# A linear-attention and ternary feed-forward block: per-part weight scales through TensorE, and norm rows in the first feed-forward tile

### What is the reference?

```python
x = L0_attn_x                                   # (4, 2048, 512)
xn = layernorm(x)                               # no weights, eps 1e-5
# attention, 16 heads of 32, 64 random features
q, k, v = split(xn @ w_qkv.T)                   # w_qkv (1536, 512)
feature(z) = exp(z @ rf.T / 8 - norm(z))        # rf (64, 32)
kv = sum_n feature(k)[n] * v[n]; normalizer = feature(q) . sum_n feature(k)
s = (feature(q) @ kv / (normalizer + 1e-6)) @ w_out.T + b_out
# feed-forward with ternary weights; gamma = mean|W| + 1e-6
tern(W) = sign(W) * min(round(|W / gamma|), 1)
h = gelu(xn @ tern(W_fc).T)                     # W_fc (2048, 512)
g = silu((layernorm(h) * ln_w + ln_b) @ tern(W_proj).T)
return x + s * g
```

### What does the change do?

- The K part of `w_qkv` is loaded ahead of the small tensors. K, V and Q, `w_out`, the random features and `ln_w` each get a scale of their own, in three steps: K alone, then V and the random features, then the rest. VectorE finds a maximum per partition, TensorE transposes it into one row, VectorE reduces the row, and a matmul with ones spreads it to all partitions. GpSimd's partition reduction is gone.
- ScalarE makes the high part of K in two halves before the first tile, that of V in setup tile 0 and those of Q and `w_out` in tile 1. The low parts follow on VectorE at the same places. The value projection takes the low part of its weights last.
- In the first x tile the high f16 parts are made by ScalarE (GpSimd before).
- In the setup tiles ScalarE takes V's results out of PSUM (VectorE before), and GpSimd makes the first ternary step (`negative`, VectorE before).
- `W_fc` is made ternary in tile 2 (tile 1 before) and `W_proj` in tile 3, with the sums of magnitudes spread over tiles 0 to 3.
- The norm rows move into the first feed-forward tile: the sums ahead of its steps, the two spreading matmuls near its end, into two banks.

The diff, cut to its core:

```diff
+            sp.dma_start(ident32[:, :], c_ident).then_inc(ld_id, 16)
...
+            load_part(1)
+            for dst, src in ((heads32, c_heads), (lnwb[:, 0, :], ln_w), (lnwb[:, 1, :], ln_b)):
                 sp.dma_start(dst, src).then_inc(ld_small, 16)
             for h in range(4):
                 sp.dma_start(rfT[h * DH:(h + 1) * DH, :], rf).then_inc(ld_small, 16)
...
+            load_part(2)
+            load_part(0)
             sp.dma_start(region[3].rearrange("p (k n) -> p k n", k=KD),
                          w_out.rearrange("(k p) n -> p k n", p=P)).then_inc(ld[3], 16)
...
+            def load_fc(i):
+                c = ORDER[i]
+                sp.wait_ge(v_wlo, i + 2)
+                sp.dma_start(region[c], w_fc[c * P:(c + 1) * P, :]).then_inc(ld[c], 16)
+            def load_proj(i):
+                c = ORDER[i]
+                sp.wait_ge(v_tern, i + 1)
+                sp.dma_start(region[c].rearrange("p (j n) -> p j n", j=4), w_proj[4 * c * P:4 * (c + 1) * P, :]
+                             .rearrange("(j p) n -> p j n", p=P)).then_inc(ld[c], 16)
+            load_x(1)
+            load_fc(0)
+            load_fc(1)
+            load_x(2)
+            load_fc(2)
+            load_fc(3)
+            load_x(3)
+            load_proj(0)
+            load_proj(1)
+            load_proj(2)
+            load_x(4)
+            load_proj(3)
...
+            def gather_max(p, columns):
+                pe.wait_ge(v_max, p + 1)
+                for i, c in enumerate(columns):
+                    ins = nc.tensor.transpose(small[0:1, (1 + i) * P:(2 + i) * P], mq[:, c:c + 1], ident32[:, :])
+                ins.then_inc(pe_gm, 1)
+            def spread_max(p, c0, c1):
+                pe.wait_ge(v_gm, p + 1)
+                mm(small[:, 96 + c0:96 + c1], ones32[0:1, :], gmx[0:1, c0:c1], True, True).then_inc(pe_gb, 1)
...
+            def setup_tile(t):
+                u, f, off = 8 * t, 8 * t, t * XS
+                pe.wait_ge(t_ev, 4 * t + 4)
+                if t == 0:
+                    pe.wait_ge(a_whi, 1)
+                    project_T(u, off, D, (0,), low=1)
+                    gather_max(1, (2, 3, 4))
+                    project_T(u, off, D, (1,))
+                    spread_max(1, W_V, W_RF + 1)
+                    pe.wait_ge(a_whi, 2)
+                    project_T(u, off, D, (2,), low=2)
+                    project_T(u, off, D, (3,))
+                    pe.wait_ge(a_whi, 3)
+                else:
+                    project_T(u, off, D, (0,))
+                    kv_sums(t - 1, u - 8, SUB - 1)
+                    project_T(u, off, D, (1,))
+                    if t == 2:
+                        weight_mean(0)
+                    project_T(u, off, D, (2, 3))
+                project_v(u, off, 0, 3 if t == 0 else None)
+                if t == 3:
+                    weight_mean(1)
+                    pe.wait_ge(v_wlo, 5)
+                    pe.wait_ge(a_set, 2)
+                project_v(u, off, 1)
+                square_sums(4 * t, t)
+                project_v(u, off, 2)
+                if t == 0:
+                    pe.wait_ge(v_rf, 1)
+                for s in range(SUB):
+                    if t == 0 and s == 2:
+                        gather_max(2, (5, 6, 7))
+                    if t == 0 and s == 3:
+                        spread_max(2, W_Q, W_LN + 1)
+                    k_features(f, s)
+                    if s == 0:
+                        project_v(u, off, 3)
+                        if t == 3:
+                            project_T(PI[0], 0, 0, (0,))
+                    transpose_x(t + 1, s)
+                    if t == 3 and s < SUB - 1:
+                        project_T(PI[0], 0, 0, (s + 1,))
+                    if s:
+                        kv_sums(t, u, s - 1)
+                if t == 3:
+                    kv_sums(t, u, SUB - 1)
...
+                if b == 0:
+                    layer_norm_sums()
                 ffn_tile(n0, off0, snap(pe, ((n0 + 1) % SLOTS) * XS), True, False,
-                         p_done=PU * b + PU + 2)
+                         p_done=PU * b + PU + 2, middle=layer_norm_rows if b == 0 else None)
+                if b == 0:
+                    pe.wait_ge(v_abc, 2)
...
+                act.wait_ge(ln_xn, s + 1)
+                if s > 1:
+                    act.wait_ge(pe_t, s + 1)
+                A(xhl[:, s % 2, 0, :], xln[:, s, :], ACT.Copy).then_inc(ln_hi, 1)
+            def high_weights(c, k, half=None):
+                w = wqkv[:, 0, :, c * D:(c + 1) * D] if c < 3 else wo[:, 0, :, :]
+                raw = region[c].rearrange("p (k n) -> p k n", k=KD)
+                r = slice(0, D) if half is None else slice(half * (D // 2), (half + 1) * (D // 2))
+                A(w[:, :, r], raw[:, :, r], ACT.Copy, scale=col(k)).then_inc(a_whi, 1)
             act.wait_ge(v_scale, 1)
-            for c in (1, 2, 0, 3):
-                w, k = (wqkv[:, 0, :, c * D:(c + 1) * D], S_W) if c < 3 else (wo[:, 0, :, :], S_O)
-                A(w, region[c].rearrange("p (k n) -> p k n", k=KD), ACT.Copy, scale=col(k)).then_inc(a_whi, 1)
+            high_weights(1, S_WK, 0)
+            high_weights(1, S_WK, 1)
...
+            def setup_tile(t):
+                u, f = 8 * t, 8 * t
+                for g in range(KD):
+                    split_high(u, 4 * t, g, f)
+                    if t == 0 and g == 1:
+                        act.wait_ge(v_scale, 2)
+                        high_weights(2, S_WV)
+                    if t == 0 and g == 2:
+                        features_high()
+                    if t == 1 and g == 1:
+                        act.wait_ge(v_scale, 3)
+                        high_weights(0, S_WQ)
+                    if t == 1 and g == 3:
+                        high_weights(3, S_O)
+                    if t == 3 and g == 1:
+                        weight_sums(1, 0)
+                    if t == 3 and g == 3:
+                        weight_sums(1, 3)
+                    if g == 2:
+                        normalise(t + 1, 0)
+                for s in range(1, SUB):
+                    normalise(t + 1, s)
+                v_out(t, 0)
+                if t == 0:
+                    constants()
+                v_out(t, 1)
+                if t == 0:
+                    weight_sums(0, 1)
+                v_out(t, 2)
...
+                    if t == 0 and s == 1:
+                        weight_sums(0, 2)
+                    if t in (1, 2) and s in (1, 3):
+                        weight_sums(t - 1, ((0, 3), (1, 2))[t - 1][s // 2])
...
+            def negative(q, i):
+                c = ORDER[i]
+                pool.wait_ge(v_thr, q + 1)
+                pool.wait_ge(a_gpart, NJ * (q + 1))
+                g.tensor_scalar(ternary[q][:, c * RG:(c + 1) * RG], region[c], nthr[:, q:q + 1], 1.0,
+                                ALU.is_lt, ALU.mult).then_inc(g_neg, 1)
+            def setup_tile(t):
+                h4 = 4 * t
+                rsqrt_x(t + 1)
+                for gg in range(KD):
+                    square_high(h4, t, gg)
+                    if t == 2 and gg > 1:
+                        negative(0, gg - 2)
+                for s in range(SUB):
+                    split_x(t + 1, s)
+                    if t > 1 and s == 1:
+                        for i in range(2):
+                            negative(t - 2, (2 if t == 2 else 0) + i)
+                    if t == 3 and s:
+                        square_high(h4 + 4, t + 1, s - 1)
+                        if s > 1:
+                            negative(1, s)
+                if t == 3:
+                    square_high(h4 + 4, t + 1, SUB - 1)
...
+            def max_row(p, c0, c1, blocks):
+                dve.wait_ge(pe_gm, p + 1)
+                for c in range(c0, c1):
+                    b0, b1 = blocks[c - c0]
+                    ins = v.tensor_reduce(gmx[0:1, c:c + 1], small[0:1, (1 + b0) * P:(1 + b1) * P], AX.X, ALU.max)
+                then(ins)
+                row = gmx[0:1, c0:c1].bitcast(I32)
+                v.tensor_scalar(row, row, 0x7F800000, None, ALU.bitwise_and).then_inc(v_gm, 1)
+            def powers(p, c0, c1):
+                dve.wait_ge(pe_gb, p + 1)
+                then(v.tensor_scalar(pw[:, c0:c1], small[:, 96 + c0:96 + c1], 2.0 ** -100, None, ALU.max))
+                then(v.reciprocal(ip[:, c0:c1], pw[:, c0:c1]))
...
+            def key_scale():
+                powers(0, W_K, W_K + 1)
+                v.tensor_scalar(col(S_WK), part(ip, W_K), W_UP, None, ALU.mult).then_inc(v_scale, 1)
+            def value_scales():
+                powers(1, W_V, W_RF + 1)
...
+                then(v.tensor_scalar(col(S_WV), part(ip, W_V), W_UP, None, ALU.mult))
+                dve.sem_inc(v_scale, 1)
...
-            def make_negative(q, c):
-                dve.wait_ge(v_thr, q + 1)
-                v.tensor_scalar(ternary[q][:, c * RG:(c + 1) * RG], region[c], nthr[:, q:q + 1], None,
```

(236 more changed lines are left out.)

170 lines of the change are left out of this document (58 added, 112 removed).

### Where does the old version spend its time?

How to read it: one execution, slowest core, us unless ns; L and a number is a source line. 1 busy time by engine, 2 the same in 40 slices (tenths; PEclk the granted TensorE clock), 3 DMA queues, 4 the chain that set the end, 5 groups by cost and what they waited for, 6 DMA issues and landing times. The chain is left out here.

```text
span 2075.4 us, 40002 instructions
## 1 busy us (share of the span) xinstructions
PE 1965.0 (95%) x13752; PEld 922.5 (44%) x13752; DVE 1585.7 (76%) x2854; ACT 984.4 (47%) x1680; POOL 447.2 (22%) x434
## 2 busy tenths in 40 slices
PE   3888999999999999999999999999999999999995
PEld 1454344444455433444445544344445553344442
DVE  6888775688987676578897777568888868657888
ACT  3453434555544344455554343355554334345553
POOL 2333000022244200012244410002224420001223
PEclk9999999999999999999999999999999999999998
DMA  5130000011111000001011000001111100000011
GB/s 179 62 123 1 1 1 11 0 61 41 41 42 52 1 1 8 4 21 61 31 41 57 26 1 1 11 1 61 39 38 47 46 7 1 1 10 21 31 41 61
DMA packets 33403, 66.57 MB, mean 32 GB/s; under 512 B 3190, under 2 KB 3324, under 8 KB 32764
## 3 DMA queue, kind: packets, MB, share of 16 engines
q1 hardware_dynamic: 33276, 64.89, 9.2%
HBM read 48.10 MB, written 16.78 MB: 31 GB/s over the span
## 5 line engine op out<-in xcount | busy, mean ns | idle before, releaser
L372 PE MATMUL bank<-wpj,arena 128*128 (+1 forms) x2048 | 485.0, 379 | 2.7 <-ACT xat L727 1.4
L372 PE MATMUL bank<-xT,wfc 128*128 (+1 forms) x2048 | 481.8, 379 | 0.0
L727 ACT ACTIVATE arena<-bank 128x512 f32<-128x512 f32 (+1 forms) x536 | 308.0, 595 | 313.8 <-PE bank L372 291.8
L372 PE MATMUL bank<-xT,wqkv 128*128 128x512 f16 (+1 forms) x1536 | 355.7, 385 | 17.3 <-DVE xT L1133 7.0
L727 ACT ACTIVATE arena<-arena,wn 128x512 f16<-128x512 f32 x256 | 184.8, 722 | 288.0 <-PE bank L372 285.2
L1388 DVE SCALAR_TENSOR_TENSOR arena<-arena,wn 128x512 f16<-128x512 f32 x256 | 209.3, 817 | 139.3 <-ACT arena L727 134.1
L372 PEld LDWEIGHTS bank<-wpj,arena 128*128 128x128 f16 x2048 | 195.9, 98 | 253.4 <-ACT xat L727 18.2
L372 PEld LDWEIGHTS bank<-xT,wfc 128*128 (+1 forms) x2048 | 199.1, 98 | 241.2 <-issue 3.2
L372 PEld LDWEIGHTS bank<-xT,wqkv 128*128 128x128 f16 x1536 | 145.8, 99 | 211.7 <-issue 39.9
L1397 DVE TENSOR_TENSOR arena<-arena 128x512 f32<-128x512 f32 x240 | 213.0, 888 | 0.0
L982 POOL TENSOR_TENSOR xat<-xat,S (+1 forms) x63 | 93.9, 1491 | 431.0 <-DVE xat L1442 431.0
(11 more groups left out here) (162 smaller groups left out, 2230.6 us busy)
## 6 DMA issues: line engine op xcount, KB each, us to landing
S<-in_L_attn_x SPq DMA_DIRECT2D x17, 1024.0 KB, 5.3
kvb<-in_L_attn_x SPq DMA_DIRECT2D x64, 256.0 KB, 2.6
out<-xat SPq DMA_DIRECT2D x64, 256.0 KB, 2.1
S<-in_L_attn_w_qkv SPq DMA_DIRECT2D x3, 1024.0 KB, 7.8
S<-in_L_ffn_W_fc SPq DMA_DIRECT2D x3, 1024.0 KB, 4.8
S<-in_L_ffn_W_proj SPq DMA_DIRECT2D x3, 1024.0 KB, 8.0
xat<-in_L_attn_w_out SPq DMA_DIRECT2D x1, 1024.0 KB, 12.2
xat<-in_L_ffn_W_fc SPq DMA_DIRECT2D x1, 1024.0 KB, 4.7
```

Source lines behind the costliest of these rows:

```text
L372: return nc.tensor.matmul(o, lhsT, rhs, start=start, stop=stop, skip_group_check=True, **kw)
L727: return nc.scalar.activation(o, i, f, **kw)
```

### What were the times without the change?

| | before |
|---|---|
| time, median of 3 runs | 2076.58 us (2076.47 to 2079.69) |
| profiled execution | 2077.2 us, span 2075.4 us |
| PE busy | 1965.0 us, 95% |
| DVE busy | 1585.7 us, 76% |
| ACT busy | 984.4 us, 47% |
| POOL busy | 447.2 us, 22% |
| mean granted TensorE clock | 0.986 |

### Faster or slower?

The edit cost 0.94% of the run time.

| | before | after |
|---|---|---|
| time, median of 4 runs | 2076.52 us | 2096.2 us (2093.69 to 2100.6) |
| ratio to before | | 1.0094, 95% interval 1.0081 to 1.0107 |
| span of the profiled execution | 2075.4 us | 2094.7 us |
| mean granted TensorE clock | 0.986 | 0.980 |
| POOL busy | 447.2 us | 504.2 us |

The kernel became 0.94% slower. TensorE does start 17.6 us earlier, but the setup stage ends 13 us later. The query stage up to the first feed-forward tile takes 1.3 us more, and that tile, which now holds the norm rows' matmuls, 5.5 us more. The timeline of PE after the change, with the lines that answer to the earlier trace rows (start us, length us, engine, line, operation, idle before): the first projection, the starts of tiles 1, 2 and 3, and the first work of the query stage.

A forecast was written before the change was run, and what follows sets the result against it. TensorE is nearly always busy from the first query tile, so only the first 212 us, where it starts late and waits for VectorE, can win. Gains of 18, 6.5 and 2 to 3 us, about 27 together, give 2049 us (2038 to 2059).

The forecast's parts named there:

- its way to a slower end: GpSimd's eight negatives at 6 us more each, with TensorE queued behind: 48 us lost, near 2097 us; 0.02 for slower.
- The start: Ahead of TensorE's first projection: one search replaces four and GpSimd's reduction; 21 us against 38.95, 18 us gained.
- The setup tiles: Tiles 0 to 3 at 39, 35, 37 and 47 us: sum 158 against 164.4, 6.5 us gained.
- the price of the work that was put off: Deferred searches, scales and low parts load VectorE in tiles 0 and 1; ternary sets of 4 x 2.34 us in 2, 3.
- GpSimd as a relief for VectorE: Setup tiles 2 and 3: negatives go to GpSimd, at no more than VectorE's 2.34 us for a same-size step.
- The norm rows: 9.15 us leave the serial path before the query stage, about 7 us return in feed-forward: 2 to 3 us gained.

### Why was the prediction wrong?

**The main cause.** The change was expected to save 27 us and cost 20. What made the kernel slower than before is the comparison step of the ternary weights (the "negative" step) on GpSimd. The prediction priced it at no more than a VectorE step of the same size, 2.34 us; each of the eight took 7.2 to 7.7 us. On VectorE the comparison took 1.28 us in six of the eight and 2.17 us in two. Put back on VectorE, with all else changed, the kernel took 2074.7 us in place of 2096.2. Moved to GpSimd alone in the old kernel, it made that kernel 37.8 us slower. With a multiplication in place of the comparison the GpSimd step took 2.0 to 2.5 us and the kernel 2074.7 us, so it is the comparison, not the size or the bf16 output, that is dear there. The prediction named this as its way to a slower end, at 6 us more a step (about 5 came), but gave it 0.02: no row before showed a comparison on GpSimd, and a price taken from another engine carries no such certainty. That the bad case it named, 2097 us, lies beside the measured 2096.2 is luck: the comparison cost the kernel 21.5 us and not 48, and the rest of the forecast was 25.7 us too fast.

**How it spread.** Against the same kernel with the comparison on VectorE, the four setup tiles took 204.2 us in place of 183.0. The steps stand in GpSimd's order ahead of the splits of x, so TensorE waited 11.3 us for x, and not at all with the comparison on VectorE. It waited 10.4 us, against 2.7, for the low parts of the squares, which VectorE makes; 7.2 of these at the end of tile 3, behind a ternary step that had itself waited 5.3 us for GpSimd's comparison. Its waits for VectorE's part of the key features were 18.7 us in all against 17.4, 9.9 us at once in tile 2 against 6.4. The matmuls themselves took 152.5 us against 148.4, with a granted clock of 0.81 in tile 2 against 0.92. The other waits were 3.3 us shorter.

VectorE slows beside the comparison: a 64-column step took 4.51 us against 0.23, a ternary step 6.66 against 2.34. The Trainium skill, page "SBUF — State Buffer", section "Who interferes with whom", says that the ports which VectorE and GpSimd share are an exclusive lock, and that a VectorE instruction with two SBUF inputs contends with a GpSimd instruction that reads SBUF. The trace agrees in kind: the 4.51 us step has two SBUF inputs and began 0.13 us behind a GpSimd comparison, and with the multiplication in its place a step that began 0.12 us behind a GpSimd step of 1.97 us took 1.91 us and ended 0.06 us behind that step's end. The comparison's own record ends 2.5 us after the VectorE step's, and seven more such VectorE steps, of 0.22 or 0.23 us each, lie within it; why they were not held up is not shown, and the profile calls GpSimd spans rough.

**The start: right.** The first projection was put at 21 us and came at 21.4, against 38.95. One search, a transposed row and a matmul with ones do replace the four searches and GpSimd's reduction.

**The setup tiles: under-sized even without GpSimd's comparison.** They were put at 39, 35, 37 and 47 us, 158 in sum. With the multiplication on GpSimd, at about the price that the prediction had put, they took 46.9, 37.0, 43.7 and 56.5, 184.1 in sum, and the kernel took 2074.7 us, 25.7 above the forecast. With the comparison on VectorE they took 46.9, 37.0, 42.8 and 56.4, 183.0 in sum, so the whole early start was used up and that kernel is level with the old one (ratio 0.9995, 0.9986 to 1.0005). The step that failed here is the price of the work that was put off: 3 to 7 us a tile on top of a tile that TensorE bounds, without a sum of what stands in VectorE's order. VectorE was busy for 81, 80, 84 and 78% of the four tiles of that kernel, and the work put off stands ahead of the square roots that the key features need. In tile 0 these are the searches of Q's weights and of the output weights (2 x 2.28 us): TensorE waited 5.1 us and then ran 4.8 us at a granted clock of 0.52. Cut to 128 columns, they gave back 6.9 us of 2074.7, more than the work removed, which was at most 4.6 us. With all negatives left out, 12.0 us of VectorE work in tiles 2 and 3, the kernel took 9.2 us less. The old kernel did its searches in time in which TensorE could not run anyway; moving them later did not remove them. These two account for about 16 of the 26 us; what holds the rest, above all in tile 3 (53.9 us without negatives, 47 expected), was not isolated.

**GpSimd as a relief for VectorE: no gain even when cheap.** The prediction counted the negatives as taken off VectorE. With the multiplication of 2.0 to 2.5 us on GpSimd in their place the kernel was just as fast as with them on VectorE, while leaving them out altogether gave 9.2 us. What VectorE was spared it lost beside GpSimd: for the same instructions of tiles 2 and 3 it was busy 78.0 us with GpSimd's multiplications and 68.4 us without them.

**The norm rows: right.** 2 to 3 us gained were forecast. Put back behind the setup tiles, they cost 2.6 us by the stretches concerned; that kernel as a whole was 5.4 us slower, and the rest is not explained by them.

### What carries over to other kernels?

Price a step on the engine that will run it, by a row with the same operation; where there is none, the chance of a bad price belongs in the range. When one-off work is moved out of the wait ahead of TensorE's start, ask which engine does it and what stands behind it in that engine's order: it was free there, and once it lay ahead of something that TensorE waits for, here at most 4.6 us of searches cost 6.9 us. What moving elementwise work to GpSimd gives VectorE must be measured on both: here VectorE's busy time grew by 9.5 us beside eight GpSimd steps of 2.0 to 2.5 us.

### What did the runs show of the hardware?

- A GpSimd tensor-scalar step over 128 x 2048 fp32 with bf16 output took 7.15 to 7.65 us as is-less-than and multiply, and 2.0 to 2.5 us as multiply and multiply, with the same threshold operand. VectorE did the comparison in 1.28 us in six of eight and in 2.17 us in two.
- Beside a GpSimd step of 1.97 us a VectorE step over 128 x 64 with two SBUF inputs took 1.91 us in place of 0.23, and beside a comparison of 7.15 us such a step took 4.51 us.
- A wait of 5.1 us was followed by 4.8 us of TensorE work at a granted clock of 0.52: 24 feature matmuls took 1.47 us where they take 0.84 us at full clock, so by an estimate from these rows, 4.79 x (1 - 0.52), the wait cost some 2.3 us more than its own length.
